# Feed forward: token maxima by one engine over four channel groups at a time, and a convolution tap issued one position later

**Trace summary.** One profiled execution on the slowest core, in us unless ns is written; L12 is line 12 of the kernel. 1 busy time (PEld: TensorE's weight loads), 2 busy tenths in 40 slices (PEclk: granted clock), 3 DMA queues, 4 the chain that ended last, 5 costly groups with the idle time before them and its releaser, 6 DMA issues.

```text
span 2637.9 us, 55015 instructions; the slowest of 8 cores (2620.6 to 2637.9 us)
## 1 busy us (share of the span) xinstructions
PE 2234.6 (85%) x17540; PEld 1276.1 (48%) x17540; DVE 1611.1 (61%) x3387; ACT 1870.8 (71%) x2471; POOL 625.0 (24%) x552
## 2 busy tenths in 40 slices
PE   4878888785688888997889999999986688888997
PEld 1434434343455555563445555555543455555563
DVE  2467787634877788772524545444444778877772
ACT  2567788742678777884459999999941677777885
POOL 2222222100033233334232222221100023333332
PEclk9989988897899999998899999999998889999999
DMA  7476676555001111003511000000327101111000
GB/s 211 160 216 201 200 223 210 183 175 210 33 9 49 49 49 41 33 33 111 161 49 34 18 18 18 18 2 2 97 85 258 41 9 49 49 49 41 33 33 32
DMA packets 103866, 230.26 MB, mean 87 GB/s; under 512 B 8226, under 2 KB 57508, under 8 KB 102564
## 3 DMA queue, kind: packets, MB, share of 16 engines
q1 hardware_dynamic: 103588, 226.75, 26.3%
HBM read 184.78 MB, written 41.94 MB: 86 GB/s over the span
## 4 chain that ended last, share of the span: by engine, by line
PE 50%; DVEq 14%; DVE 12%; ACT 9%; issue 8%; DMA 5%; POOL 2%; SPq 1%; ACTq 0%; POOLq 0%
PE f_y L1274 10%; PE f_h L1258 8%; PE s L668 7%; ACT PR L822 5%; PE o0b L690 4%; DVEq L1439 4%; PE m0b L628 4%; PE s L616 4%; PE s L757 3%; PE o1b L690 3%; DVEq L1429 3%; DVE T L1427 2%; PE m0a L628 2%; PE o2b L690 2%; ACT T L1324 2%
## 5 line engine op out<-in xcount | busy, mean ns | idle before, releaser
L822 ACT ACTIVATE PR<-s,LC 128x1024 bf16<-128x1024 f32 (+1 forms) x832 | 841.1, 1070 | 157.4 <-PE s L668 121.7
L1258 PE MATMUL f_h<-XQT,W1T 128*128 128x258 bf16 x4096 | 579.7, 290 | 148.3 <-DVE U L1430 135.1
L1258 PEld LDWEIGHTS f_h<-XQT,W1T 128*128 128x128 fp8e4 x4096 | 415.5, 103 | 329.9 <-issue 191.2
L1274 PE MATMUL f_y<-W2T,HQ 128*128 128x512 fp8e4 x2048 | 536.1, 391 | 22.8 <-ACT HQ L1357 15.5
L1390 POOL TENSOR_TENSOR HS<-HS,SB 128x1024 f32<-128x1024 f32 x128 | 325.3, 2570 | 320.4 <-ACT SB L1369 320.1
L1324 ACT ACTIVATE T<-f_h,CONVB,CONVP 128x256 f32<-128x256 f32 x512 | 285.6, 558 | 135.8 <-PE f_h L1258 131.1
L668 PE MATMUL s<-QT,KT 64*128 64x512 bf16 (+3 forms) x1664 | 325.9, 386 | 47.1 <-ACT PR L822 43.8
L1427 DVE SCALAR_TENSOR_TENSOR T<-f_h,CONVP,T 128x256 f32<-128x256 f32 x512 | 245.9, 480 | 190.1 <-ACT T L1324 164.4
L1274 PEld LDWEIGHTS f_y<-W2T,HQ 128*128 128x128 bf16 x2048 | 200.4, 100 | 211.4 <-issue 59.2
L1430 DVE SCALAR_TENSOR_TENSOR U<-f_h,CONVP,T 128x256 f32<-128x256 f32 x512 | 247.8, 484 | 40.8 <-issue 3.0
L1333 ACT ACTIVATE HS<-U 128x256 f32<-128x256 f32 x512 | 208.5, 408 | 46.0 <-DVE U L1430 45.9
(11 more groups left out here) (162 smaller groups left out, 2689.2 us busy)
## 6 DMA issues: line engine op xcount, KB each, us to landing
WU<-w SPq DMA_DIRECT2D x64, 512.0 KB, 5.2
AXIN<-w SPq DMA_DIRECT2D x44, 512.0 KB, 4.9
AXIN<-x SPq DMA_DIRECT2D x24, 512.0 KB, 6.4
WST<-wqkv SPq DMA_DIRECT2D x24, 512.0 KB, 7.8
AXIN<-xb SPq DMA_DIRECT2D x24, 512.0 KB, 4.9
W1T<-w1q SPq DMA_DIRECT2D x8, 1024.0 KB, 13.3
XIN<-xa SPq DMA_DIRECT2D x16, 512.0 KB, 5.7
W2T<-w2q SPq DMA_DIRECT2D x8, 1024.0 KB, 10.7
```

Source lines behind the costliest of these rows:

```text
L822: s.activation(free_ap(PR, (n % PRING) * 1024 + r * 128, w), free_ap(SC[n % 2], r * 128, w), AF.Exp, scale=0.125, bias=LC[:, 28 + c % 2:29 ...
L1258: mm = t.matmul(g["f_h%d" % (n % 3)][:, 0:XW], W1T[:, d * DH + ch * 128:d * DH + (ch + 1) * 128], XQT[:, x0 + d * XW:x0 + (d + 1) * XW], s ...
L1274: mm = t.matmul(g["f_y%d" % (2 * k + half)][:], HQ[:, (m % QRING) * TCH + k * 128:(m % QRING) * TCH + (k + 1) * 128], W2T[:, ch * D + half ...
```

**Old kernel.**

| what | value |
|---|---|
| time, median of 3 | 2638.28 us (2637.72 to 2641.86) |
| the profiled execution, slowest core | 2637.9 us span (the cores 2620.6 to 2637.9) |
| busy, share of the span | PE 85%, ACT 71%, DVE 61%, POOL 24% |
| busy of 100 us in the first feed forward (900 to 1000 us) | PE 88.42, DVE 77.36, ACT 79.13, POOL 25.62 us; clock granted 0.95 |
| VectorE's two taps, 512 each | 245.9 and 247.8 us busy |
| running maximum, 112 folds | 193.7 us busy |
| \|HS\| by ScalarE, 128 times | 135.5 us busy |

**Computes.**

```python
def act_quant(x):
    scale = 127.0 / jnp.clip(jnp.max(jnp.abs(x), axis=-1, keepdims=True), 1e-05)
    return jnp.clip(jnp.round(x * scale), -128, 127) / scale

def bit_linear(x, w):           # xq: act_quant(x), wq: w as -1, 0, 1 with one scale
    return jnp.einsum('bsd,hd->bsh', xq, wq)

h = bit_linear(x, w1)                                    # 1024 -> 4096
h = depthwise_conv1d(h.transpose(0, 2, 1), conv_w, conv_b)   # 3 taps along the tokens
h = h.transpose(0, 2, 1)
h = jax.nn.silu(h)
return bit_linear(h, w2)    # act_quant: maximum of |h| over the 4096 channels of a token; 4096 -> 1024
```

**Patch.** The absolute values by ScalarE, the tile `AB` and its semaphore go. VectorE reads four groups of `HS` with a reduction over the groups (maximum of the absolute value) into one of eight 256-wide slots of `AM`; after 32 groups one reduction over the eight slots makes `AMF`. GpSimd's scaling in place waits for that reduction. The third tap of group p-1 is issued after the second tap of group p, with a semaphore `tap1` between the two taps of a group in place of the drain. `AM` holds 2048 elements instead of 1024 in the place of `AM` and `AB`.

```diff
@@ ffn_act
                          AF.Silu).then_inc(S["silu"], 1)
-            if n % 4 == 3:
-                G = n // 4
-                s.wait_ge(S["silu"], n + 1)
-                if G:
-                    s.wait_ge(S["hamx"], G)
-                s.activation(g["AB"][:], HS[:, ((n - 3) % RING) * TCH:((n - 3) % RING + 4) * TCH],
-                             AF.Abs).then_inc(S["habs"], 1)
@@ ffn_pool
-            p_.wait_ge(S["habs"], G + 1)
+            p_.wait_ge(S["hamx"], G + 1)
@@ ffn_dve
         if p < NS:
-            ch, b, k = p % HC, p % URING, p % 3
-            hb = g["f_h%d" % k]
-            t0, u = T0[:, k * TCH:(k + 1) * TCH], U[:, b * TCH:(b + 1) * TCH]
+            ch, k = p % HC, p % 3
+            hb, t0 = g["f_h%d" % k], T0[:, k * TCH:(k + 1) * TCH]
             v.wait_ge(S["tap0"], p + 1)
-            if p >= URING:
-                v.wait_ge(S["silu"], p - URING + 1)
             v.scalar_tensor_tensor(t0, hb[:, 1:1 + TCH], CW[:, ch * 3 + 1:ch * 3 + 2], t0,
-                                   OP.mult, OP.add)
-            v.drain()
-            v.scalar_tensor_tensor(u, hb[:, 2:2 + TCH], CW[:, ch * 3 + 2:ch * 3 + 3], t0,
+                                   OP.mult, OP.add).then_inc(S["tap1"], 1)
+        if 0 < p <= NS:
+            n = p - 1
+            ch, b, k = n % HC, n % URING, n % 3
+            v.wait_ge(S["tap1"], n + 1)
+            if n >= URING:
+                v.wait_ge(S["silu"], n - URING + 1)
+            v.scalar_tensor_tensor(U[:, b * TCH:(b + 1) * TCH], g["f_h%d" % k][:, 2:2 + TCH],
+                                   CW[:, ch * 3 + 2:ch * 3 + 3], T0[:, k * TCH:(k + 1) * TCH],
                                    OP.mult, OP.add).then_inc(S["conv"], 1)
         if p % 4 == 3 and p > 3 and (p - 7) // 4 < NS // 4:
             G = (p - 7) // 4
-            v.wait_ge(S["habs"], G + 1)
-            if G % 8 == 0:
-                v.tensor_copy(AM[:], g["AB"][:]).then_inc(S["hamx"], 1)
-            else:
-                v.tensor_max(AM[:], AM[:], g["AB"][:]).then_inc(S["hamx"], 1)
-            v.drain()
+            v.wait_ge(S["silu"], 4 * G + 4)
+            v.tensor_reduce(AM[:, G % 8 * TCH:(G % 8 + 1) * TCH],
+                            free_ap(HS, (4 * G % RING) * TCH, [[1, TCH], [TCH, 4]]),
+                            AX.X, OP.max, apply_absolute_value=True).then_inc(S["hamx"], 1)
             if G % 8 == 7:
-                v.tensor_max(AM[:, 0:512], AM[:, 0:512], AM[:, 512:1024])
                 v.drain()
-                v.tensor_max(g["AMF"][:], AM[:, 0:256], AM[:, 256:512])
+                v.tensor_reduce(g["AMF"][:], free_ap(AM, 0, [[1, TCH], [TCH, 8]]), AX.X, OP.max)
                 v.drain().then_inc(S["hmax"], 1)
```

More of the change, by code:

```diff
@@ L1481 @@
             "ldw2_2", "ldw2_3", "ldr0", "ldr1", "stx0", "stx1", "xvar", "xpow",
-            "xrs", "xn", "xq", "xtr", "xcol", "xpad", "h", "tap0", "conv", "silu", "habs",
+            "xrs", "xn", "xq", "xtr", "xcol", "xpad", "h", "tap0", "tap1", "conv", "silu",
             "hamx", "hmax", "hmaxt", "hdiag", "hbc", "hrow", "hm", "hround", "hq", "hqfree", "y",
@@ L1549, in ffn_tiles @@
                 sb(st, "DG", TCH); sb(st, "SB", 2 * TCH); sb(st, "PAD1", 256)
-                sb(st, "AM", 1024); sb(st, "AB", 1024); sb(st, "T0", 3 * TCH)
+                sb(st, "AM", 8 * TCH); sb(st, "T0", 3 * TCH)
                 sb(st, "U", URING * TCH); sb(st, "AMF", TCH); sb(st, "PAD2", 128)
```

**Estimate beforehand.** VectorE, with its drains, was taken to set the feed forward's pace. About 100 us less occupied time there, 40% or so given back for the later third tap, left 60 us from 2638: 2577 us predicted, 2525 to 2625.

**After the run.** The kernel now needs 5.3% more time.

The kernel with the change is slower: 1.0534 of the time before, 95% interval 1.0502 to 1.0566, about 141 us on 2638.0 us. Its four runs took 2771.62 to 2918.57 us, median 2838.57 us; in some runs, of this kernel and of others here, the cores of one die or of both ran longer at a lower granted clock, and the ratios leave such runs out while the medians do not. The profiled execution has a span of 2787.5 us against 2637.9 us.

A forecast was written before the change was run, and what follows sets the result against it.

The forecast's parts named there:

- The given-back part: Third tap one position later, TensorE two banks ahead instead of three: 40% or so of the 100 us lost again.
- VectorE loses about 100 us of occupied time: VectorE's total gain from reductions replacing copies, folds and their drains, and from the drain between the taps going.
- VectorE sets the pace: In the feed forward, VectorE with its drains sets the pace; TensorE stood idle 135.1 us for the third tap.
- the drain behind the running maximum: On the feed forward's chain of waits, 800 to 1190 us, this VectorE drain was given 10.4%.
- The stalls of the folds against GpSimd, 57 us: Running maximum on VectorE, stretched while GpSimd scales: mean 1729 ns against median 1218, 112 x 0.51 = 57 us of stalls.
- The same of the new one: New VectorE reduction over 1024 elements never over 1220 ns, like the existing one; 128 x 1.2 = 155 us against 194.
- The closing reduction, 2.4 us: Final VectorE step over 2048 elements per tile, about 2.4 us, costing some 1 us more per tile, 16 us.
- The drain between the taps, 50 us: VectorE's drain between the taps, about 0.1 us, goes 512 times: 50 us gained.
- The way to the other side: Lost slack exposes 0.8 us per four groups in 128 blocks, over VectorE's gain: 2680 us; slower overall given 0.11.

**Why the prediction was wrong.**

It said 2577 us, 2525 to 2625, from 100 us less of occupied time on VectorE, of which 40% would be given back for a third tap that comes one position later. The ratio was 1.0534, about 2779 us.

The main cause: TensorE may fill an f_h bank only when the third tap of its last group is done, and with that tap one position later it leads by two banks instead of three. With the late tap alone, and the old maxima, the kernel took 2771.81 us (1.0480 [1.0424, 1.0536]) and TensorE's wait for the third tap rose from 135.1 to 274.5 us. With no late tap at all, but TensorE told to wait as if it had two banks, it took 2793.45 us (1.0567 [1.052, 1.0614]) and waited 285.0 us. With the new reductions alone it took 2643.1 us, 0.9991 [0.9961, 1.0021] of the time before.

Two terms of the sum failed: 40 us of loss for the late tap, which measured 127 us, and 100 us of gain for VectorE's lighter work, of which nothing came with the reductions as they are. By size they weigh about alike in the miss of 200 us; the first alone made the kernel slower.

- **The given-back part, "40% or so of the 100 us".** This step failed first. The mechanism was named rightly, the size was not: it was taken as a share of the gain, without a reason, and the late tap alone costs 4.8% or 127 us of 2638, three times the 40 us allowed, whatever the closed gap gave back already taken off. A sum from rows of the kernel before, made here after the fact, could have warned. ScalarE's tap takes 0.56 us and VectorE's two 0.48 us each, so 1.5 us pass from a product to its third tap even with nobody in the way. TensorE has 2.6 us to do meanwhile with two banks (0.86 us of f_y, 0.90 of f_h, 0.86 of f_y) and one more position, 1.76 us, with three. So by this estimate 1.1 us of lead were left, where 2.9 us had been. Nearly every longer work on the way is above 1.1 us: the reduction 1.94 us, the pair of roundings by ScalarE 2.3 us, two statistics 1.4 us with their small followers, the closing reduction 3.6 us.
- **The gain, "VectorE loses about 100 us of occupied time".** This failed too. Half of it was the gap between the taps, told below. The other half, from the maxima, turned round: with the new reductions alone VectorE was busy 1686.7 us, 75.6 us more than before, and the time did not change. With reductions of 1.21 us, as forecast, and the tap in its old place, the one run took 2602.18 us, some 36 us under the time before. So this half failed by the price of the reduction.
- **"VectorE sets the pace".** Not as a full engine. It was busy 77 to 80% in the feed forward before. With the reductions alone it was busy 75.6 us more in the whole program and the time stayed, though ScalarE's 135 us of absolute values had gone in the same kernel. With neighbours read, 93.2 us less of reductions (154.8 against 248.0 us) brought some 40 us. Occupied time of VectorE is not device time one for one. Nor is the share of the chain in "the drain behind the running maximum" the price of a drain: its piece of 3.58 us from 966.65 us spans the fold itself, 3.31 us from 966.92 us.
- **The stalls of the folds against GpSimd, 57 us.** Right as a mechanism: no reduction took over 1970 ns and no scaling of GpSimd over 2389 ns, where folds had reached 3311 ns and scalings 3357 ns. The Trainium skill, SBUF — State Buffer, section Who interferes with whom, has the port pair of VectorE and GpSimd as an exclusive lock. By that page's section SBUF: two separate sides, a VectorE operation with two SBUF inputs contends for it, and the trace agrees: the two-input folds stretched, the one-input reductions did not.
- **"The same of the new one", 1.2 us for 1024 elements.** Wrong: 1.94 us, 248.2 us for 128 of them instead of 155 us, which is more than the stretched folds (193.7 us). The reductions over 1024 elements in the old trace, in two places of the program (1209 and 1217 ns on the mean), read their elements side by side; the new one reads them 1 KB apart. With four neighbours read instead, it took 1210 ns. The Trainium skill, SBUF — State Buffer, in its note on cachelines under Door 1: The DMA port swizzle, says that accesses which cross to a new 16-byte line pay a penalty; the 1938 against 1210 ns agree with that.
- **The closing reduction, 2.4 us.** The same slip: 3.6 us. At one place of the trace it stood, with the reduction ahead of it, before a third tap for which TensorE waited 5.08 us.
- **The drain between the taps, 50 us.** Not shown as a gain. With a semaphore in the drain's place and the order kept, the gap stayed (0.58 against 0.56 us) and the kernel took 2650.99 us. In the runs where it closed, other work stood between the two taps of a group, and the third tap came later. What the closed gap alone is worth stays open.
- **The clock.** It was not in the sum. f_h was busy 28.6 us more for the same matmuls; behind the stop of 5.08 us the granted clock was 0.50 (1.2 GHz), and over stretches of 100 us 0.88 to 0.91 instead of 0.93 to 0.95.
- **The way to the other side.** The prediction named the lost lead as the strongest rival, at 2680 us. The way was the one that came, and its price was still 100 us too low.

What divides the loss: with the third tap ahead of the next second tap, but still behind the long work at the end of the position, the kernel's ratio was 1.0251. So of the 5.3% about 2.8 points are the place behind a tap that waits for the next product, about 2.1 the long work let in between, and some 0.5 the semaphore. These are differences of ratios whose intervals are up to 1 point to either side, so the split is rough. What is firm is that the late tap by itself costs 4.8% and one bank less by itself 5.7%. Not tried: a fourth bank for f_h under the late tap. This kernel has three f_h banks, four for f_y and one that two kinds of transposition share.

**What to carry to other kernels.**

Before moving the operation that frees a producer's buffer, write down the ring of waits: product, taps, bank free, next product. Compare what is left of the lead with the longest work that any engine on it may do in between. Busy time on an engine that is 78% busy is not device time: 75.6 us more of it on VectorE, with less on ScalarE, changed nothing here. One buffer of lead on the engine that the others feed was worth 5%. The time of a reduction is to be taken from a row with the same distance between its elements.

**What the runs showed of the hardware.**

- A VectorE reduction of 1024 fp32 elements into 256 took 1938 ns with elements 1 KB apart and 1210 ns with neighbours; 2048 elements 1 KB apart took 3607 ns.
- Taps on VectorE that do not depend on the one just before start 0.40 us apart although one takes 0.48 us (975.31, 975.71 us); with a drain between them it was 0.56 us, and with a wait on the engine's own semaphore 0.58 us. VectorE's busy time fell from 1686.7 to 1649.7 us when the taps of different groups were interleaved, with the same instructions; an estimate of 512 overlaps of 0.08 us, 41 us, agrees with that. It shortened no kernel here.
- After TensorE had stood still for 5.08 us, eight matmuls took 1.88 us at a granted clock of 0.50, against 1.05 us at 1.00.
- A VectorE fold with two SBUF inputs took 1218 ns at the median and up to 3311 ns while GpSimd scaled, and GpSimd's scaling up to 3357 ns instead of 2357 ns; beside one-input reductions the scaling never took over 2389 ns and the reductions never over 1970 ns.
